# A mixture-of-experts kernel: selecting and counting the next expert's slots one quarter chunk later

## The diff under test

From the second expert of a layer on (`m >= NC`), the four picks of the next expert move on TensorE from the ends of quarters 0 and 2 of the first two chunks to the ends of quarters 1 and 3. On VectorE the four counts move from quarters 1, 3, 1, 3 of those chunks to quarter 2 of the first, quarters 0 and 2 of the second, and quarter 0 of the third, where they stand behind `rows_lo` and, in the third chunk, ahead of `w1_lo`. The picks and counts of the first two experts of a layer stay where they are.

```diff
@@ VectorE, ffn @@
                         if more:
-                            if m >= NC and c < 2 and t % 2 == 1:
-                                count_slots(ahead - E0, ahead, 2 * c + t // 2)
+                            if m >= NC and (c, t) in ((0, 2), (1, 0), (1, 2), (2, 0)):
+                                count_slots(ahead - E0, ahead, 2 * c + t // 2 - 1)
                             if c == 2 and t < 2:
                                 w1_lo(ahead, t)
@@ TensorE, ffn @@
                         if m >= 1:
                             fc2(n - 1, t)
-                        if NC <= m and ahead < E0 + NE and c < 2 and t % 2 == 0:
+                        if NC <= m and ahead < E0 + NE and c < 2 and t % 2 == 1:
                             pick(ahead, 2 * c + t // 2)
```

## The computation

```python
def ffn(x, norm_weight, router_w, router_b, fc1_w, fc1_b, fc2_w, fc2_b):
    xn = x_flat * rsqrt(mean(x_flat * x_flat) + EPS) * norm_weight
    probs = softmax(xn @ router_w.T + router_b)
    gates, idx = top_k(probs.T, cap)                 # 8 experts, cap = T // 8
    xe = xn[idx]
    hmid = gelu(einsum('ech,efh->ecf', xe, fc1_w) + fc1_b[:, None, :])
    ye = einsum('ecf,ehf->ech', hmid, fc2_w) + fc2_b[:, None, :]
    out = zeros.at[flat_idx].add(ye * gates)         # and divided by the sum of gates

x = x + 0.5 * ffn(layernorm(x))
x = x + attention(layernorm(x))
x = x + 0.5 * ffn(layernorm(x))
```

## The kernel as it stood

| | before |
|---|---|
| time, median of 3 | 2131.57 us (2129.06 to 2132.29) |
| time of the profiled execution | 2131.16 us |
| its span in the trace | 2129.4 us |
| TensorE matmuls busy | 1914.1 us, 90% |
| VectorE busy | 1398.9 us, 66% |
| ScalarE busy | 1435.2 us, 67% |
| GpSimd busy | 1211.6 us, 57% |
| granted TensorE clock, mean | 0.942 |

### Its profile

How to read it: one execution, slowest core, us unless ns; L and a number is a source line. 1 busy time by engine, 2 the same in 40 slices (tenths; PEclk the granted TensorE clock), 3 DMA queues, 4 the chain that set the end, 5 groups by cost and what they waited for, 6 DMA issues and landing times. The chain is left out here.

```text
span 2129.4 us, 40935 instructions
## 1 busy us (share of the span) xinstructions
PE 1914.1 (90%) x14780; PEld 1344.1 (63%) x14780; DVE 1398.9 (66%) x3900; ACT 1435.2 (67%) x2801; POOL 1211.6 (57%) x1366
## 2 busy tenths in 40 slices
PE   4743899999999999899999999428999999999997
PEld 4631566666666666667777777315666666666665
DVE  6978865555555554378888888788655555555542
ACT  6864667666666666568888887546676666666763
POOL 4302477676776767634444443124776767676765
PEclk9655999999999999999999999759999999999999
DMA  8885466565565555445555564213664646565543
GB/s 299 301 277 178 96 118 112 88 127 89 103 115 97 98 75 80 79 128 156 156 159 152 146 153 128 92 30 102 117 112 86 131 83 109 106 98 96 84 71 40
DMA packets 354059, 259.03 MB, mean 122 GB/s; under 512 B 229440, under 2 KB 333120, under 8 KB 353600
## 3 DMA queue, kind: packets, MB, share of 16 engines
q1 hardware_dynamic: 296512, 189.12, 33.1%
q0 software_dynamic: 57344, 67.29, 21.6%
HBM read 121.03 MB, written 101.71 MB: 105 GB/s over the span
## 5 line engine op out<-in xcount | busy, mean ns | idle before, releaser
L1183 DVE SCALAR_TENSOR_TENSOR hid_l<-hf,hid_h 128x512 f16<-128x512 f32 x512 | 354.8, 697 | 435.7 <-ACT hid_h L666 433.4
L1372 PE MATMUL ps<-w_h,hid_h 128*128 128x256 f16 x2048 | 558.3, 273 | 0.0
L1373 PE MATMUL ps<-w_l,hid_h 128*128 128x256 f16 x2048 | 558.3, 273 | 0.0
L1374 PE MATMUL ps<-w_h,hid_l 128*128 128x256 f16 x2048 | 558.2, 273 | 0.0
L771 ACT ACTIVATE hf<-ps,b 128x512 f32<-128x512 f32 x512 | 346.7, 677 | 96.0 <-PE ps L1374 91.0
L560 POOL DMA_INDIRECT xe<-z_d,tok x256 | 269.9, 1054 | 225.7 <-issue 224.9
L1372 PE MATMUL ps<-xt,w_h 128*128 128x512 f16 x1024 | 389.6, 380 | 0.0
L1373 PE MATMUL ps<-xt,w_h 128*128 128x512 f16 x1024 | 389.6, 380 | 0.0
L1374 PE MATMUL ps<-xt,w_l 128*128 128x512 f16 x1024 | 389.2, 380 | 0.0
L666 ACT ACTIVATE ys<-yb,weight 128x256 f32<-128x256 f32 x256 | 128.0, 506 | 340.3 <-DVE yb L1201 331.6
L666 ACT ACTIVATE hid_h<-hf 128x512 f16<-128x512 f32 x512 | 322.4, 630 | 16.3
(11 more groups left out here) (282 smaller groups left out, 3740.8 us busy)
## 6 DMA issues: line engine op xcount, KB each, us to landing
w_st<-fc_t SPq DMA_DIRECT2D x32, 1024.0 KB, 5.9
xin<-x SPq DMA_DIRECT2D x32, 512.0 KB, 5.5
z_d<-zz SPq DMA_DIRECT2D x32, 512.0 KB, 3.9
xa<-x_d SPq DMA_DIRECT2D x32, 512.0 KB, 4.6
out<-x SPq DMA_DIRECT2D x32, 512.0 KB, 5.2
z_d<-z SPq DMA_DIRECT2D x32, 512.0 KB, 6.0
xe<-z_d,tok POOLq DMA_INDIRECT x256, 3.2
xt<-xs SPq DMA_TRANSPOSE x256
```

Source lines behind the costliest of these rows:

```text
L1183: dve.scalar_tensor_tensor(hid_l[:, n % 2, f, :], hf[:, f % HF, :], HS, hid_h[:, n % 2, f, :], ALU.mult, ALU.subtract).then_inc(s_hl, 1)
L1372: pe.matmul(dst, lh, rh, start=first, stop=False)
L1373: pe.matmul(dst, lh, rl, start=False, stop=False)
L1374: return pe.matmul(dst, ll, rh, start=False, stop=last)
```

## Measured

The edit hardly moved the run time (+0.27%).

| | before | after |
|---|---|---|
| time, median of 15 | 2131.25 us (2128.46 to 2135.07) | 2136.79 us (2135.46 to 2139.64) |
| time of the profiled execution | 2131.16 us | 2133.49 us |
| its span | 2129.4 us | 2131.8 us |
| PE / DVE / ACT / POOL busy, us | 1914.1 / 1398.9 / 1435.2 / 1211.6 | 1913.9 / 1392.9 / 1436.2 / 1206.2 |
| granted TensorE clock, mean | 0.942 | 0.942 |

The ratio is 1.0027, with a 95% interval of 1.0019 to 1.0035: slower by 5.5 us (4.0 to 7.5). So the two traces are compared stretch by stretch, not by their spans.

The account below looks back on a forecast made before the run. The prediction took TensorE to bound the stage, with VectorE having slack; 12 handovers times 0 summed to 0, so it forecast 2131.5 us, range 2128.5 to 2135, with chance 0.87 of staying within 0.2%.

Parts of the forecast that it names:

- TensorE bounds the stage and the work on it stays the same: While experts run, TensorE is busy the whole chunk at full clock, 21.25 of 21.25 us; the change removes 0, adds 0.
- 0.6 us of room is left for the third selection: Second chunk: count 1 follows the low halves, ends by 659.2 us; selection 2 comes at 659.8, where room was over 3.
- one such handover stands for all twelve: Whole sum: 12 handovers (six experts, two layers), each taken to cost 0, total 0.
- The way to slower that was named: Second chunk's low halves come late; TensorE stands some 0.6 us at each of 12, giving 2139 us; slower: chance 0.10.
- The crowded third chunk: VectorE, third chunk: count 3 delays the weight op by 1.7 us; idle 1.14 us and shorter gaps absorb it.

## Afterwards

### Why the prediction was wrong

The kernel got slower by 0.27% (2131.25 to 2136.79 us) where no change was forecast. A handover is the two chunks in which the next expert's slots are selected on TensorE and counted on VectorE, in four parts; the change moves twelve of them, six in each layer. **Main cause:** at the first one that it moves in each layer, the second count now stands on VectorE behind the low halves of the next chunk's rows (what is left of each f32 value beside its f16 high half). There alone these come over 3 us late, because ScalarE, which makes the high halves first, is held 5.1 and 5.0 us by a scatter that has yet to free its output buffer. TensorE then stands at its third selection for 2.4 and 2.2 us. With only those two handovers moved the kernel took 2137.12 us, all of the loss; with all the others moved and those two left, 2131.63 us, none of it; with only that count taken ahead of the low halves, 2130.49 us; with ScalarE's high halves taken ahead of the held output, 2129.22 us (the kernel before took 2131.66 us beside these four).

- **That TensorE bounds the stage and the work on it stays the same** held. Its busy time differs by 0.2 us, and a chunk with selections takes 21.28 us after, 21.25 before. By the Trainium skill (TensorE: Matmul & The Clock Gate, Step-by-step: what each phase is for) matmuls stay in program order and only weight loads are pulled ahead. The trace agrees, since the whole stream behind the selection moved by the wait, 13.19 us for a stretch of 10.64. A few tiny matmuls that wait cost as much as large ones.
- **That 0.6 us of room is left for the third selection** held where it was read, in the middle of a layer: it is 0.9 us after (count done 659.80, selection 660.72). The prediction took the whole count of 1.69 us; the selection waits only for its part up to the sum, and not for the two operations that follow.
- **That one such handover stands for all twelve** is the step that failed: "12 handovers times 0 = 0". The rows came from the fifth moved handover of the first layer, deep in the steady state. At the first one of the first layer the trace of the kernel before already showed the low halves starting 4.84 us behind the selection instead of 1.59, after 4.22 us of idle ended by ScalarE. Less 0.9 us of room, that foretells a wait of 3.25 - 0.9 = 2.35 us; 2.38 was seen. In the second layer they started 3.46 us behind it, which foretells 1.87 - 0.9 = 1.0 us; 2.24 was seen, for ScalarE was held 3.69 us before and 4.99 after, and that difference could not be read from before. The sum should have read two waits of 1 to 2.4 us, less what the later first selection gives back.
- **The way to slower that was named** was the right mechanism (the low halves come late when ScalarE lags, and the selection stands), with the wrong size and spread: it gave 0.6 us at each of 12, 7 us and 2139; it was 2.4 us at 2 of 12, 5 us by the trace. It got a chance of 0.10, though the trace of the kernel before showed the place and, for one layer, the size.
- **Not in the sum at all:** a gain. The first selection no longer waits for the marks of the slots' tiles at that handover, which had cost 0.33 and 0.46 us. With the late count or the late rows mended the kernels took 2130.49 and 2129.22 us against 2131.66, the right way, but neither interval is clear of 1.
- **The crowded third chunk** came out at no cost, as was said, but not by the step given. The weight operation is pushed back by 1.6 us against the chunk's own start (1.7 was forecast). Short gaps take up 0.7 us of that. The idle 1.14 us that was to take up the rest is 1.14 us after as well, because ScalarE, which ends it, is late with VectorE. VectorE stays 0.9 us late for two more quarters and has caught up when the next chunk's turn for low halves comes; TensorE has no wait there.
- **Left open:** the traces account for 4.2 us net, the medians differ by 5.5. That is within the interval (4.0 to 7.5), and no run here tells whether more than chance is in the rest.

### What to carry to other kernels

When an operation is moved behind another on the same engine, it takes over all of that one's waits: look for the latest start of the new predecessor among all repetitions, not for its usual one. The first repetitions after a warm-up are the ones to read, since catch-up work (here two chunks of scatters in a row) can hold buffers there. Such a hold may vary, so read it in every layer and add room: here it was 5.1 and 3.7 us in one trace. A wait of 4.2 us on an engine off the critical path costs nothing until something short that the critical engine needs is put behind it. A kernel with slack everywhere else can lose at two places of twelve what no other place shows.

### What the runs showed of the hardware

The granted clock answered differently to two waits of TensorE. Around a wait of 3.9 us for tile marks, in the third chunk of the first layer, the clock of the next stretch was below full; behind the new wait of 2.4 us it stayed full. By stretch, the kernel before and then the kernel after (window, length, busy time of PE, PEld, DVE, ACT and POOL, granted clock, DMA share, GB/s):

```profile
252.00:264.00 12.00, 12.00 (x78) 7.78 (x79) 7.95 (x23) 6.40 (x11) 7.40 (x8) 0.89 0.76 162
```

```profile
241.00:249.40 8.40, 4.55 (x34) 3.08 (x33) 8.16 (x13) 3.87 (x8) 5.74 (x4) 0.92 0.34 99
249.40:262.80 13.40, 13.40 (x78) 8.12 (x79) 9.27 (x25) 6.66 (x11) 8.63 (x8) 0.79 0.68 146
...
310.60:323.70 13.10, 10.73 (x77) 7.11 (x76) 5.01 (x19) 6.66 (x14) 10.97 (x8) 1.00 0.60 72
323.70:334.40 10.70, 10.69 (x77) 7.33 (x78) 6.37 (x21) 7.39 (x12) 8.27 (x8) 1.00 0.78 111
```

The first row of after ends with the wait of 3.9 us, the third with the wait of 2.4; the row below each is the stretch behind it. The two differ in the length of the wait and in where it stands, and no run here separates the two.

The same 78 matmuls took 12.0 us in one execution and 13.4 in the other, in code that the change leaves alone; the kernels with the count and with the rows in mended order had 13.2 and 12.0. In the second layer the same stretch took 13.1 us both before and after. A single trace can so differ by 1.4 us at this one place, a third of the 4.2 us studied here, and only stretches that bear on the question should be compared.
